# Scatter stage: statistics closed in two parts, and ten of the 32 tiles normalised among ScalarE's copies

**Trace summary.** One profiled execution on the slowest core, in us unless ns is written; L12 is line 12 of the kernel. 1 busy time (PEld: TensorE's weight loads), 2 busy tenths in 40 slices (PEclk: granted clock), 3 DMA queues, 4 the chain that ended last, 5 costly groups with the idle time before them and its releaser, 6 DMA issues.

```text
span 954.0 us, 42650 instructions
## 1 busy us (share of the span) xinstructions
PE 850.4 (89%) x17816; PEld 700.5 (73%) x17816; DVE 683.2 (72%) x2096; ACT 614.4 (64%) x1294; POOL 49.8 (5%) x168
## 2 busy tenths in 40 slices
PE   6999669999999999999999888986767699999995
PEld 3444459999999999999999887773556466666663
DVE  2237467777777777777777568545978999999993
ACT  2544646656666666666666345624667799999995
POOL 0000000000000000000000000000001122222220
PEclk9999989999999999999999899996886999999998
DMA  9500000000000000000000005020000000000001
GB/s 329 220 1 0 2 2 4 4 2 0 0 0 0 0 0 0 0 0 0 0 0 3 3 3 199 5 100 37 1 1 1 2 14 22 22 22 22 22 23 34
DMA packets 10492, 26.22 MB, mean 27 GB/s; under 512 B 1072, under 2 KB 7472, under 8 KB 9264
## 3 DMA queue, kind: packets, MB, share of 16 engines
q1 hardware_dynamic: 10416, 25.13, 7.1%
HBM read 20.93 MB, written 4.19 MB: 26 GB/s over the span
## 4 chain that ended last, share of the span: by engine, by line
PE 44%; DVE 27%; ACT 9%; issue 8%; DVEq 1%; ACTq 0%
PE bank L626 17%; PE bank L670 7%; PE bank L1773 3%; DVE shi L821 2%; DVE h L818 2%; ACT area_s L708 2%; DVE small L1961 2%; PE bank L1827 2%; ACT tc L715 2%; PE bank L1235 2%; PE bank L1739 1%; DVE area_x L1967 1%; DVE area_x L846 1%; PE bank L1336 1%; DVE res L863 1%
## 5 line engine op out<-in xcount | busy, mean ns | idle before, releaser
L626 PE MATMUL bank<-shi,area_h 128*128 128x64 f16 x4096 | 198.7, 194 | 8.5 <-DVE shi L821 8.4
L626 PE MATMUL bank<-area_x,area_w 128*128 (+1 forms) x6144 | 201.5, 193 | 4.7 <-issue 3.6
L626 PEld LDWEIGHTS bank<-shi,area_h 128*128 128x128 f16 x4096 | 188.5, 99 | 10.3 <-DVE shi L821 9.3
L626 PEld LDWEIGHTS bank<-area_x,area_w 128*128 128x128 f16 x6144 | 190.6, 98 | 6.2 <-issue 5.8
L708 ACT ACTIVATE area_s<-bank,tiny 128x256 f32<-128x256 f32 x256 | 107.0, 468 | 113.6 <-PE bank L626 112.3
L626 PE MATMUL bank<-slo,area_h 128*128 128x64 f16 x2048 | 138.1, 194 | 0.0
L626 PEld LDWEIGHTS bank<-slo,area_h 128*128 128x128 f16 x2048 | 126.0, 98 | 0.0
L670 PE MATMUL bank<-area_x,area_w 128*128 128x256 f16 x576 | 73.3, 278 | 21.2 <-DVE area_x L846 18.5
L818 DVE SCALAR_TENSOR_TENSOR h<-area_s,tc 128x128 f32 (+1 forms) x128 | 37.3, 291 | 59.2 <-ACT tc L715 59.2
L803 DVE SCALAR_TENSOR_TENSOR area_s<-area_s 128x128 f32<-128x128 f32 x128 | 36.8, 288 | 54.7 <-ACT area_s L708 54.7
L670 PEld LDWEIGHTS bank<-area_x,area_w 128*128 128x128 f16 x576 | 53.4, 99 | 30.7 <-DVE area_x L846 20.4
(11 more groups left out here) (265 smaller groups left out, 1596.1 us busy)
## 6 DMA issues: line engine op xcount, KB each, us to landing
h<-in_xt SPq DMA_DIRECT2D x8, 512.0 KB, 12.6
out_xt<-res SPq DMA_DIRECT2D x16, 256.0 KB, 2.5
area_w<-in_wqkv SPq DMA_DIRECT2D x1, 3072.0 KB, 11.0
area_x<-in_low SPq DMA_DIRECT2D x8, 256.0 KB, 11.8
h<-in_wh SPq DMA_DIRECT2D x2, 1024.0 KB, 14.6
h<-in_wx SPq DMA_DIRECT2D x2, 1024.0 KB, 15.6
area_s<-in_wsm SPq DMA_DIRECT2D x2, 768.0 KB, 8.1
area_h<-in_wo SPq DMA_DIRECT2D x1, 1024.0 KB, 11.1
```

The costliest lines, as they stand in the source:

```text
L626: mm = pe.matmul(gbank(l, s)[:, b * N:(b + 1) * N], w[:, k, b * P:(b + 1) * P], src(k), start=False, skip_group_check=True, stop=(last and ...
```

**Timings so far.**

| what | value |
|---|---|
| time, median of 3 runs | 949.54 us (948.85 to 953.61) |
| the profiled execution's own time | 955.82 us |
| its span in the profile | 954.0 us |
| TensorE busy | 850.4 us (89%) |
| VectorE busy | 683.2 us (72%) |
| ScalarE busy | 614.4 us (64%) |
| mean granted clock of TensorE | 0.958 of full speed |
| the scatter: from the first weight rounding on ScalarE (675.9) to the last statistics (702.6) | 26.7 us |

**Computes.**

```python
ao = jnp.einsum('hbid,hde->hbie', av, Wo) + bo
outs = jnp.zeros_like(t).at[b_ids, tok].add(ao)
y = t + outs
mu = jnp.mean(y, axis=-1, keepdims=True)
var = jnp.var(y, axis=-1, keepdims=True)
yn = (y - mu) * jax.lax.rsqrt(var + 1e-05) * ln_g + ln_b
...
x = x + _L2_ffn_ref(...)
x = x + _L3_ffn_ref(_L3_cond_ref(cond_1024, x, ...), ...)
```

**Modification.** VectorE closes the statistics of tiles 0 to 9 (`spread`) behind tile 11, and forms their inverse root and offset (`deviation`) behind tile 14; ScalarE takes the root of these ten behind its copy 12 and normalises one pair behind each of its copies 17, 20, 23, 26 and 29. The other 22 tiles have their statistics, root and inverse behind the last tile, as before. The three roundings stand behind copies 4, 7, 10 (were 4, 9, 14), the clips at tiles 8, 11, 14 (were 8, 13, 18), the stores behind copies 14, 18, 22 (were 18, 22, 26). TensorE's first two turned pairs wait for the additions that free their banks. The wait for the residual's bias is gone from VectorE.

```diff
--- before.py
+++ after.py
@@ -965,6 +965,12 @@
         def listed(table, i, half):
             return table.get(2 * i + half, []) if isinstance(i, int) else []
 
+        def early_norm(act, g):
+            if g == 0:
+                act.wait_ge(sg("norm_by"), 4)
+            if g < FIRST:
+                normed(act, g)
+
         def normed(act, g):
             for u in (2 * g, 2 * g + 1):
                 act.activation(htok[:, u], htok[:, u], ACT.Identity, bias=nmr[:, u:u + 1], scale=rstd[:, u:u + 1])\
@@ -972,6 +978,8 @@
 
         def turned(pe, g):
             pe.wait_ge(sg("yn"), 2 * g + 2)
+            if g < 2:
+                pe.wait_ge(sg("y"), NT - 1 + g)
             before = [x for x in range(g) if TURN_BANK[x] == TURN_BANK[g]]
             if before:
                 pe.wait_ge(sg("x3_done"), KB * (before[-1] + 1))
@@ -1379,15 +1387,16 @@
                     act.wait_ge(sg("y_ps"), u - 3)
                 act.copy(aok[u % 4], bank[4 + u % 4][:, 0:D]).then_inc(sg("aok"), 1)
 
-                if u in (4, 9, 14):
-                    quant_round(act, (u - 4) // 5)
-                if u in (18, 22, 26):
-                    quant_store(act, (u - 18) // 4)
-            act.wait_ge(sg("moments"), 2 * NT + 1)
-            act.activation(rstd, rstd, ACT.Sqrt).then_inc(sg("act_out"), 1)
-            act.wait_ge(sg("moments"), 2 * NT + 3)
-            for g in range(FIRST):
-                normed(act, g)
+                if u in (4, 7, 10):
+                    quant_round(act, (u - 4) // 3)
+                if u in (14, 18, 22):
+                    quant_store(act, (u - 14) // 4)
+                if u == EARLY_N + 2:
+                    root(act, 0)
+                if u >= EARLY_N + 7 and (u - EARLY_N - 7) % 3 == 0:
+                    early_norm(act, (u - EARLY_N - 7) // 3)
+            root(act, 1)
+            act.wait_ge(sg("norm_by"), 8)
             act.wait_ge(sg("w3_own"), W3_OWN)
             for g in range(2):
                 z_high(act, g)
@@ -1490,6 +1499,29 @@
                                       out_bank(m, 1)[:, 256 * k:256 * k + 256].rearrange("p (f u c) -> p f u c", f=2, c=CAP),
                                       vec[:, BO + k:BO + k + 1], None, ALU.add)
             i.then_inc(sg("ao_dve"), 1)
+
+        EARLY_N = 10
+
+        def spread(dve, u0, u1, n):
+            dve.wait_ge(sg("moments"), n)
+            for u in range(u0, u1):
+                i = dve.bn_aggr(mv[:, u], stats[:, u])
+            half = int(u0 > 0)
+            i.then_inc(sg("norm_by"), 1)
+            dve.wait_ge(sg("norm_by"), 4 * half + 1)
+            dve.tensor_scalar(rstd[:, u0:u1], mv[:, u0:u1, 1], EPS_LN, None, ALU.add).then_inc(sg("norm_by"), 1)
+
+        def deviation(dve, u0, u1, half):
+            dve.wait_ge(sg("act_out"), 7 + half)
+            dve.reciprocal(rstd[:, u0:u1], rstd[:, u0:u1]).then_inc(sg("norm_by"), 1)
+            dve.wait_ge(sg("norm_by"), 4 * half + 3)
+            dve.scalar_tensor_tensor(nmr[:, u0:u1], mv[:, u0:u1, 0], -1.0, rstd[:, u0:u1], ALU.mult, ALU.mult)\
+               .then_inc(sg("norm_by"), 1)
+
+        def root(act, half):
+            e = slice(0, EARLY_N) if half == 0 else slice(EARLY_N, NT)
+            act.wait_ge(sg("norm_by"), 4 * half + 2)
+            act.activation(rstd[:, e], rstd[:, e], ACT.Sqrt).then_inc(sg("act_out"), 1)
 
         def l2_dve(dve):
             chosen(dve, 1)
@@ -1531,26 +1563,21 @@
             for u in range(NT):
                 if u == 2:
                     quant_weights(dve)
-                if u in (8, 13, 18):
-                    quant_clip(dve, (u - 8) // 5)
+                if u in (8, 11, 14):
+                    quant_clip(dve, (u - 8) // 3)
                 dve.wait_ge(sg("y_ps"), u + 1)
                 dve.tensor_tensor(htok[:, u], bank[u % 4][:, 0:D], htok[:, u], ALU.add).then_inc(sg("y"), 1)
                 if u >= 1:
                     dve.wait_ge(sg("y"), u)
                     dve.bn_stats(stats[:, u - 1], htok[:, u - 1]).then_inc(sg("moments"), 1)
+                if u == EARLY_N + 1:
+                    spread(dve, 0, EARLY_N, EARLY_N)
+                if u == EARLY_N + 4:
+                    deviation(dve, 0, EARLY_N, 0)
             dve.wait_ge(sg("y"), NT)
             dve.bn_stats(stats[:, NT - 1], htok[:, NT - 1]).then_inc(sg("moments"), 1)
-            for u in range(NT):
-                dve.wait_ge(sg("moments"), u + 1)
-                dve.bn_aggr(mv[:, u], stats[:, u]).then_inc(sg("moments"), 1)
-            dve.wait_ge(sg("moments"), 2 * NT)
-            dve.tensor_scalar(rstd, mv[:, :, 1], EPS_LN, None, ALU.add).then_inc(sg("moments"), 1)
-            dve.wait_ge(sg("act_out"), 7)
-            dve.reciprocal(rstd, rstd).then_inc(sg("moments"), 1)
-            dve.wait_ge(sg("moments"), 2 * NT + 2)
-
-            dve.scalar_tensor_tensor(nmr, mv[:, :, 0], -1.0, rstd, ALU.mult, ALU.mult).then_inc(sg("moments"), 1)
-            dve.wait_ge(sg("res_b"), KB)
+            spread(dve, EARLY_N, NT, NT)
+            deviation(dve, EARLY_N, NT, 1)
 
             for g in range(FIRST):
                 back(dve, g)
```

**Outcome.** Run time stayed within half a per cent, up by 0.27%.

The changed kernel took 953.52 us (median of 19 runs, 951.32 to 955.26), the kernel before 949.54 us (19 runs on the same chip, 947.78 to 953.61). The ratio is 1.0027, 95% interval [1.0015, 1.0040]: about 2.6 us slower (0.0027 x 949.54), where about 1.7 us faster had been forecast. The medians lie further apart, 4.0 us: the runs of the kernel before fall into two groups, twelve at 947.8 to 950.6 us and seven at 951.8 to 953.6, so that its median sits in the lower one, while all runs of the changed kernel lie between 951.3 and 955.3.

What follows compares the result with a forecast made beforehand. The prediction took a serial passage behind the scatter (statistics, closing, root, normalising) as the bound. Later last statistics (1.7 us) against the shorter passage put the fourth layer near 711, not 712.7, gaining about 1.8 us: 947.8 us, range 944.0 to 951.0.

Steps and rivals of the forecast that it cites:

- the length of the scatter: In the scatter: ScalarE's last copy at about 703 us, 3 us later; VectorE's last statistics near 704.3, 1.7 us later.
- The saving behind the scatter: From last statistics to fourth layer's first split: 5.03 us of normalising and 0.69 us of closings come off, 3.4 us less.
- The clock ahead of the first step: Before the fourth layer: TensorE still idles some 3 us, so its clock falls to 0.50; otherwise up to 2 us gained.
- The way to the other side: Scatter, copies 17 to 23: stalled ring, clock falls, last copy at 706 or later, about 951.5 us; no separate chance given.
- likeliest case: ScalarE's work from copy 4 on fills the scatter; fourth layer starts about 1.8 us earlier, kernel 947.8 us.

**Why the prediction was wrong.**

**The main cause.** The change puts 5.5 us of normalising and a 1.28 us table load among ScalarE's copies, where the engine already had three roundings and three stores of 2.0 us each, and it puts the early closing of the statistics, which ScalarE has to wait for, into the same stage. In the trace ScalarE is busy 25.7 of the 31.4 us from its first rounding to the last statistics, and its slack before the copies falls from 4.1 to 0.8 us. While it normalises and stores, no copies come, TensorE has nothing to scatter, and VectorE's waits grow from 2.7 to 5.5 us. The scatter takes 4.73 us more and the passage behind it gives back 3.64. With the normalising alone moved behind the last copy the scatter was 3.3 us shorter (last statistics at 28.15 us for 31.44), 1.1 us of which stood before any normalising, beside a better clock early in that trace; the passage behind it was only 0.5 us longer, and the kernel was at 1.0007 [0.9984, 1.0030] of the one before, where the changed kernel was at 1.0027 [1.0015, 1.0040].

**The step that failed: the length of the scatter.** The prediction placed the last statistics 1.7 us later than before. They came 4.7 us later, counted from the first rounding. It had added up ScalarE's busy times and placed the last copy 3 us later, 27.1 us behind the first rounding; it came 4.9 us later, at 29.2. Measured were 25.7 us of work and, on top, 3.4 us of ScalarE waiting in line: 1.9 us for VectorE's early closing, 0.7 us for the first pair's offset and 0.8 us for TensorE. The prediction names none of these waits, and its 27.1 us leave room for 1.4 us of them. The rest of the miss, 1.1 us, is VectorE. The prediction let it catch up its lag behind ScalarE; but the early closing, inverse and offset had moved 1.3 us of its work into the scatter (0.75, 0.17, 0.20 and 0.17 us), which the sum took off the passage behind and added nowhere, and it starved in the middle and then ran its full pace of 0.66 us a tile to the end. It still finished 2.3 us behind the last copy, as before (2.5), where 1.3 had been forecast.

**How the lengthening divides.** Two traces with the clock at 1.00 all through the scatter give the first half: with the quantisation (rounding, clipping and storing) moved alone the last statistics come at 25.72 us, with the early closing and root added to it, and the normalising behind the copies, at 28.15, so the early chain costs 2.4 us. How much of that is its waits, its table load and VectorE's added work was not separated. The normalising among the copies is the second half: from the end of the early root to the last statistics the changed kernel took 19.1 us, and 16.9 with the normalising behind the copies, 2.2 us less. Ten fillers of the same size, put into the kernel before where nothing waits for them, made the last copy and the last statistics 2.4 us later too, and the kernel 1.0035 [1.0013, 1.0057] of its time. The two halves, 2.4 and 2.2, make up the 4.73 us; the early stretch of low clock drops out, since the traces of both the kernel before and the changed one have it.

**The saving behind the scatter was right.** Between the last statistics and the first split, for which the fourth layer's first step waits, 3.4 us less had been forecast (from 10.1 to 6.7), and 3.64 were measured (10.03 to 6.39). VectorE takes the turned pairs directly behind its offsets, in place of waiting 2.4 us for TensorE.

**The clock ahead of the first step was called right, and it hid the result in the profiles.** The prediction expected TensorE's clock to fall to 0.50 in spite of the earlier turning, since TensorE still idles ahead of the first step. It did, at 710.7 us, after 4.4 us without a matmul. But the trace of the kernel before, from an execution 6.3 us above its median, was at 0.50 from 706.4 to 723.5 us, 17 us long. With the quantisation moved alone, the work behind the scatter is the same, and there the low stretch was 6.8 us long and over before the first step. The windows from the first split to the first gate (the fourth layer's first activation on ScalarE) show what that is worth (window, us, busy time of PE, PEld, DVE, ACT and POOL, then the granted clock). Before, then the kernel with the quantisation moved:

```profile
712.66:715.68 3.02, 2.87 (x26) 2.90 (x27) 1.45 (x4) 0.77 (x2) 0.00 (x0) 0.50 0.00 0
```

```profile
707.95:709.74 1.79, 1.64 (x30) 1.67 (x31) 1.45 (x4) 0.78 (x2) 0.00 (x0) 1.00 0.00 0
```

And the changed kernel:

```profile
711.27:714.29 3.02, 2.87 (x26) 2.90 (x27) 1.45 (x4) 0.00 (x0) 0.00 (x0) 0.50 0.02 5
```

So between the profiles of before and after only 0.9 us of loss is left from the first rounding to the end (278.08 and 278.96). Against the trace with the quantisation moved (276.10) it is 2.9 us, close to the 2.6 us of the ratio; of these, 1.2 us are the time from the first split to the first gate at the lower clock (3.02 for 1.79), and about 1.0 us stands beside the early stretch of low clock, which that trace lacks. The run times say the same: the changed kernel's average (953.7 us) is 0.9 us above that of the seven runs of the kernel before at 951.8 us or more (952.8), and 4.9 above that of the other twelve (948.8), which have no counterpart among its own. In another 31 runs of the kernel before, the 13 with a mean granted clock of 0.964 or more took 949.3 us on average and the other 18 took 952.9; in the changed kernel the five with such a clock took 953.0 and the other 14 took 953.9. What sets the runs near 949 us apart, and why the changed kernel has none, was not tested, since each kernel has one trace.

**The way to the other side.** It had been named: stores and normalisings stall the ring of copies, TensorE idles in the scatter and its clock falls inside it, the last copy comes 3 us later still, and the kernel takes 951.5 us. That is what happened in kind: the last copy came 1.9 us later than placed, and the clock fell inside the scatter at 686.8 us. The fall itself had little to do with it: the first pair's offset was ready 3.9 us behind the early root, as in the trace where the clock stayed at 1.00. The prediction's range ended at 951.0 us, below its own figure for this way. Its likeliest case had ScalarE's work fill the stage, and for an engine that is full every wait that the sum leaves out goes straight to the end.

**Other explanations.** The new places of rounding, clipping and storing cost nothing that can be measured (1.0007 [0.9984, 1.0030]). Shortening ScalarE's waits alone gains little: with the root two copies later, its two waits shrank by 0.9 us and the last copy came 0.65 us earlier, in a trace that lacks the early stretch of low clock. Without the three stores in both kernels, the change lengthened the scatter by 2.3 us in place of 4.7 and made the first split 1.4 us earlier. Whether it then makes the whole kernel faster stays open (956.13 and 955.30 us, with overlapping intervals).

The Trainium skill, "ScalarE: Activation LUTs", section "What ACT_TABLE_LOAD costs", gives about (N+335)/1.2 ns for an activation with one pointer operand on N elements, about 93 ns more for a second one, and an overlap of about 93 ns back to back. The trace agrees: the stores take 2.0 us at N = 2048 with one, and the normalising 5.03 us for ten at N = 256 with two, where an estimate from the skill's figures is 4.9. So ScalarE's work could be sized well; its waits could not. The same section adds about 1.38 us of draining to each 1.28 us table load. That does not show here: in the kernel with the fillers, where ScalarE had been idle, the root's activation starts 1.29 us after the load does, and with the root two copies later, where ScalarE had been busy, the load starts directly behind a copy (683.75 us) and the root's activation 1.67 us later, 0.39 us of which are its wait for VectorE.

**What to carry to other kernels.**

Before moving work from behind a pipelined stage into it, add the moved work to the busy time of the in-order engine that feeds the stage and compare with its measured slack there (here 4.1 us, against 6.8 us to be added); if it doesn't fit, count every wait of that engine as lost. The engine may have room a little later: directly behind its last copy ScalarE waited 4.1 us for VectorE in the changed kernel, and the same normalising placed there cost 0.5 us behind the scatter and saved 2.2 in it. And when the profiled execution lies well above the median, compare its stages from a common event and look at the granted clock before believing the spans, and see whether the run times form groups.

**What the hardware showed beside that.**

A fill by GpSimd held up VectorE. In the two kernels without stores GpSimd wrote three matrices of zeros (128x2048 each), and a VectorE instruction on 128x4 elements, 0.16 us before, took as long as the fills did. GpSimd's and VectorE's timelines in the kernel before without stores:

```profile
665.88 5.36 POOL L2040 MEMSET area_h<- 128x2048 bf16 x3
...
666.11 5.15 DVE L1640 TENSOR_SCALAR mx<-mx 128x4 uint32<-128x4 uint32 x1
671.29 0.17 DVE L1641 TENSOR_SCALAR mx<-mx 128x4 f32<-128x4 f32 x1
```

The 5.0 us fall on the chain into the scatter, in both kernels alike (ScalarE waits 7.7 us for its first rounding's scales, for 2.6 before), and are the likely reason that the two were 0.3 to 0.4% slower than the kernel before although they did less. The Trainium skill, "SBUF — State Buffer", section "SBUF: two separate sides", states that GpSimd and, among others, a VectorE instruction in a 2-port mode take a shared pair of ports as an exclusive lock for a whole instruction, and that the other fully blocks. The trace agrees that VectorE blocks: its instruction ends at 671.26 us, 0.02 us after the last of the three fills (671.24), so it was held across several instructions of GpSimd and not one. Whether it ran in such a mode the trace does not tell.
